# A sampled-softmax loss on one core: the vector engine's masks in the accumulating form, scores scaled by a power of two, x transposed by fours from tile 8, and the last dots behind the last minimum

## The chip, the cores and the metric

One core of a Trainium2 chip runs the program. The metric is the device time of one launch in microseconds. The engines are TensorE (PE; its weight loads are PEld), VectorE (DVE), ScalarE (ACT), GpSimd (POOL) and SyncE (SP). Each runs its own list of instructions in order, and they wait for each other on semaphores. Everything is fp32 data (fp32r is the same data in the form in which TensorE takes it).

## The reference

```
inputs = front_emb[movie_id]                     # 2048 x 64, a gather by row
true_w, true_b = after_emb[labels], after_bias[labels]      # labels: 2048 target ids
samp_w, samp_b = after_emb[sampled_ids], after_bias[sampled_ids]   # 1024 x 64, 1024
true_logits    = sum(inputs * true_w, -1) + true_b
sampled_logits = inputs @ samp_w.T + samp_b                 # 2048 x 1024
# both minus the log of the expected count of their id (a log-uniform sampler)
hits = sampled_ids[None, :] == labels[:, None]
sampled_logits = where(hits, sampled_logits - 1e9, sampled_logits)
logits = concat([true_logits[:, None], sampled_logits], 1)
loss   = logsumexp(logits, 1) - logits[:, 0]
```

## The kernel before, in words

The 2048 rows of the batch are 16 tiles of 128. GpSimd fetches all embedding rows by indirect DMAs of 128 rows each (`gather`, L221), 40 in all, one behind the other: 8 for the sampled weights (`w_rows`), 16 for the inputs (`x_rows`), 16 for the rows of the labels (`t_rows`). TensorE turns the weights in four quarters (`turn_w`, L242), the split correction terms (`turn_b`, L249) and the inputs in groups of tiles (`turn_x`, L258, groups in `X_GROUPS`), by multiplying with an identity. ScalarE copies each turned piece out of PSUM (`raise_w` L318, `raise_x` L323, and L346, L351 for the corrections), VectorE stores the rounding rest beside it (`lower_w` L389, `lower_x` L404), so that one tile's scores are six matmuls of 512 columns (`score`, L277 to L279: high part, low part, correction; twice). The scores are negated, so that a minimum is the row's maximum. `keep_busy` (L264) are matmuls whose result nobody reads.

For each tile t VectorE runs `mask_and_reduce` (L494; "the minimum" below): scores plus mask, written back to PSUM, and the row's minimum into `lowest`. ScalarE then runs `exps` (L327): the exponentials with their row sum. Three slots of two PSUM banks hold the scores of three tiles, so the scores of tile t wait for the exponentials of tile t-3. The mask of a tile is 1e9 where a sampled id equals the row's label. Eight of the sixteen are made by ScalarE in two instructions (`square` L308, `hit` L313), eight by VectorE in one (`make_mask` L384). VectorE makes its first two between the third and the fourth quarter of the weights, two more beside the first inputs, and the other four in the loop over tiles, behind tiles 1, 3, 5 and 7.

Behind tiles 10, 12 and 14 VectorE runs `dot` on four tiles of labels each (a product L508 and a sum L510). After the last tile ScalarE takes the logarithms of the sums (L367), VectorE combines them, does the last four tiles' dots one by one (L504), and after two small ScalarE steps the loss goes out.

The order on each engine is the order in which the code is written; nothing plans it. Semaphores that matter below: `w_turned`, `b_turned`, `x_turned` and `logits_ok` are raised by TensorE's last matmul of a step, `x_high_ok` and `exp_ok` by ScalarE, `xT_ok`, `lowest_ok` and `dve_mask` by VectorE.

## Time and profile before

| | us |
|---|---|
| median of 3 runs | 95.75 |
| lowest and highest | 94.65, 96.03 |
| the profiled execution | 95.29 |
| its span, first to last instruction | 93.5 |
| busy: DVE, PE, ACT, POOL | 44.6, 41.3, 42.2, 39.3 |

The profiled execution's own time is 1.79 us above its span. No engine is busy for half of the span, so the busy times alone don't tell what ends last. A start and a length in us are given for each instruction of the trace; a row with "x2" merges neighbours. The bracket at the end of a row is the idle time of that engine just before it, and the operation that ended it; "remote" and "issue" there mean that the profile shows nothing that did.

### The profile page before, as it was taken

Reading aid. Unit: us, or ns where it says so; the run is one execution under the profiler, and the core shown is the slowest. Engines: PE = TensorE matmul, PEld = TensorE weight load, DVE = VectorE, ACT = ScalarE, POOL = GpSimd, SP = SyncE. Lnnn points to the kernel's source line nnn. Section 1 sums busy time; section 2 is a strip of 40 time slices with the busy share of each in tenths; the row PEclk is TensorE's granted clock in tenths of the full one; section 3 lists DMA queues with packets and bytes.
Section 4 is the critical chain, followed back from the end, with each engine's and each line's share of the span. In section 5 each row is a group of like instructions: output and inputs, shape, how many; then the busy total and the mean of one; then the engine's idle time right before and its main releaser. Section 6 shows DMA issues by size and latency. Waiting matters only on the chain.

```text
span 93.5 us, 603 instructions
## 1 busy us (share of the span) xinstructions
PE 41.3 (44%) x137; PEld 27.9 (30%) x137; DVE 44.6 (48%) x129; ACT 42.2 (45%) x69; POOL 39.3 (42%) x48
## 2 busy tenths in 40 slices
PE   0006798200153980000000993029998779867000
PEld 0003635000112740000000771027775557544000
DVE  4888867001311200000501000796999959999560
ACT  5079588001105200000003300499898999987621
POOL 3487777787777788777777800000000000000000
PEclk9999999955555555555555559755799999999985
DMA  1722220111101111110111100000000000000000
GB/s 21 210 58 57 55 58 18 28 28 28 28 14 28 28 28 29 29 25 19 28 29 29 29 14 0 0 0 0 0 0 0 4 7 0 0 0 0 0 0 4
DMA packets 1716, 2.17 MB, mean 23 GB/s; under 512 B 945, under 2 KB 945, under 8 KB 1713
## 3 DMA queue, kind: packets, MB, share of 16 engines
q0 software_dynamic: 1280, 1.59, 7.7%
q1 hardware_dynamic: 432, 0.55, 2.2%
q8 instruction: 1, 0.02, 0.1%
q14 instruction: 3, 0.02, 0.1%
HBM read 2.13 MB, written 0.01 MB: 23 GB/s over the span
## 4 chain that ended last, share of the span: by engine, by line
another core or an unknown queue 41%; ACT 30%; issue 8%; DVE 8%; DMA 4%; POOL 3%; PE 3%; DVEq 0%
ACT psum L327 13%; ACT masks L308 6%; ACT masks L313 6%; DVE psum L494 4%; POOL w_rows L221 3%; ACT xT L323 3%; DMA w_rows<-after_twice,rows 3%; DMA id_cols<-ids 2%; ACT wT_high L318 1%; DVE masks L384 1%; PE psum L277 1%; PE psum L242 1%; ACT b_parts L351 1%; PE psum L279 1%
## 5 line engine op out<-in xcount | busy, mean ns | idle before, releaser
L277 PE MATMUL psum<-wT_high,xT 128*128 128x512 f32 x32 | 16.6, 517 | 35.2 <-issue 24.5
L494 DVE CUSTOM_DVE_ANT_0 psum<-psum,masks 128x1024 f32<-128x1024 f32 x16 | 19.5, 1233 | 21.3 <-issue 13.5
L277 PEld LDWEIGHTS psum<-wT_high,xT 128*128 128x128 f32 x32 | 7.6, 236 | 40.0 <-issue 38.8
L327 ACT ACTIVATE psum<-psum,lowest 128x1024 f32<-128x1024 f32 x16 | 17.2, 1076 | 2.3 <-DVE lowest L494 2.1
L221 POOL DMA_INDIRECT x_rows<-front,rows x16 | 15.6, 977 | 4.9 <-issue 4.9
L221 POOL DMA_INDIRECT t_rows<-after,rows x16 | 15.1, 944 | 4.9 <-issue 4.9
L323 ACT ACTIVATE xT<-psum 64x256 fp32r<-64x256 f32 (+1 forms) x9 | 3.1, 350 | 29.3 <-remote 27.4
L278 PE MATMUL psum<-wT_low,xT 128*128 128x512 f32 x32 | 15.0, 470 | 0.0
L279 PE MATMUL psum<-b_parts,ones 128*128 128x512 f32 x32 | 14.9, 467 | 0.0
L308 ACT ACTIVATE masks<-sample_ids,neg_label 128x1024 f32<-128x1024 int32 x8 | 9.2, 1144 | 3.2 <-DMA sample_ids<-sample_row 3.2
L404 DVE SCALAR_TENSOR_TENSOR xT<-psum,xT 64x256 fp32r<-64x256 f32 (+1 forms) x9 | 3.5, 388 | 12.9 <-issue 10.8
L221 POOL DMA_INDIRECT w_rows<-after_twice,rows x8 | 7.7, 967 | 3.8 <-issue 2.1
L313 ACT ACTIVATE masks<-masks,ln_big 128x1024 f32<-128x1024 f32 x8 | 9.2, 1147 | 0.0
L279 PEld LDWEIGHTS psum<-b_parts,ones 128*128 128x128 f32 x32 | 7.5, 235 | 2.0
L278 PEld LDWEIGHTS psum<-wT_low,xT 128*128 128x128 f32 x32 | 7.6, 238 | 1.2
L242 PE MATMUL psum<-ident,w_rows 128*128 128x128 f32 x8 | 2.5, 407 | 8.4 <-DMA w_rows<-after_twice,rows 8.3
L384 DVE TENSOR_SCALAR masks<-sample_ids,label 128x1024 f32<-128x1024 int32 x8 | 5.9, 752 | 0.2
L389 DVE TENSOR_TENSOR wT_low<-psum,wT_high 128x256 fp32r<-128x256 f32 x4 | 1.6, 421 | 7.3 <-issue 7.3
L318 ACT CAST wT_high<-psum 128x256 fp32r<-128x256 f32 x4 | 1.5, 366 | 7.5 <-remote 6.6
L264 PE MATMUL psum<-ones 128*128 128x512 f32 x9 | 4.7, 659 | 0.0
L258 PE MATMUL psum<-ident,x_rows 128*64 128x128 f32 x16 | 3.8, 312 | 1.0 <-DMA x_rows<-front,rows 1.0
L242 PEld LDWEIGHTS psum<-ident,w_rows 128*128 128x128 f32 x8 | 1.1, 189 | 10.2 <-issue 7.7
(79 smaller groups left out, 33.8 us busy)
## 6 DMA issues: line engine op xcount, KB each, us to landing
sample_ids<-sample_row SPq DMA_DIRECT2D x1, 512.0 KB, 4.0
x_rows<-front,rows POOLq DMA_INDIRECT x16
t_rows<-after,rows POOLq DMA_INDIRECT x16
w_rows<-after_twice,rows POOLq DMA_INDIRECT x8
id_cols<-ids SPq DMA_DIRECT2D x1, 20.0 KB, 1.6
out<-loss SPq DMA_DIRECT2D x1, 8.0 KB, 1.4
```

The source lines that it names most:

```text
L221: return pool.indirect_dma_start(dst, None, table, bass.IndirectOffsetOnAxis(ap=rows[:, col:col + 1], axis=0))
L242: m = nc.tensor.transpose(psum[:, q, i * P:(i + 1) * P], w_rows[:, 2 * q + i, 0:TWICE], ident[:, :])
L264: nc.tensor.matmul(psum[:, 7, :], ones[:, :], ones[:, 0:1].to_broadcast([P, BANK]), start=True, stop=True)
L277: nc.tensor.matmul(o, x, wT_high[:, part], start=True, stop=False)
L278: nc.tensor.matmul(o, x, wT_low[:, part], start=False, stop=False)
L279: m = nc.tensor.matmul(o, ones[:, :], b_parts[:, part], start=False, stop=True)
L308: nc.scalar.activation(masks[:, t, :], sample_ids[:, :], ACT.Square, bias=neg_label[:, t:t + 1], scale=1.0).then_inc(act_square, 1)
L313: nc.scalar.activation(masks[:, t, :], masks[:, t, :], ACT.Exp, bias=ln_big[:, 0:1], scale=-256.0).then_inc(act_mask, 1)
L323: nc.scalar.mul(xT[0:EMBED, x_cols(g)], psum[0:EMBED, x_bank(g), 0:n], -1.0).then_inc(x_high_ok, 1)
L327: nc.scalar.activation(logits(t), logits(t), ACT.Exp, bias=lowest[:, t:t + 1], scale=-1.0, accum_out=sums[:, t:t + 1]).then_inc(exp_ok, 1)
L384: V.tensor_scalar(masks[:, t, :], sample_ids[:, :], label[:, t:t + 1], -NEG_INF, ALU.is_equal, ALU.mult).then_inc(dve_mask, 1)
L494: V.tensor_tensor_reduce(out=logits(t), in0=logits(t), in1=masks[:, t, :], scale=1.0, scalar=3e38, op0=ALU.add, op1=ALU.min, accum_out=low ...
```

## The change

VectorE's masks are now made with an accumulator: `is_equal` against the label and, as the second operation, a sum along the row into a new tensor `hits` that nothing reads. The mask is then 1.0 in place of 1e9. So that it still outweighs every score, inputs and corrections are multiplied by `SHRINK`, 2 to the power -30, when they leave PSUM, and the minimum multiplies by 2 to the power 30 again with its `scale`. ScalarE's masks lose their bias (`ln_big`) and are 1.0 too. The ids that VectorE compares are a float copy, which ScalarE makes at the start.

The masks of VectorE move: one ahead of the first quarter's rest, one beside the first inputs, the other six in the loop. The inputs of tiles 8 to 15 are turned, raised and lowered in two groups of four tiles, in place of four groups of two, and TensorE turns a group at other places between the scores. The dots of the first eight tiles are one pair of instructions behind tile 11, those of tiles 8 to 11 come behind the last minimum.

```diff
--- before.py
+++ after.py
@@ -15,19 +15,21 @@
 TILES = BATCH // P
-NEG_INF = -1e9
 BANK = 512
+SHRINK = 2.0 ** -30
-X_GROUPS = [(0, 1), (1, 2)] + [(t, t + 2) for t in range(2, TILES, 2)]
+X_GROUPS = [(0, 1), (1, 2), (2, 4), (4, 6), (6, 8), (8, 12), (12, 16)]
 ACT_MASKS = (0, 1, 2, 5, 8, 10, 12, 14)
 BATCHED = 12
-T_GROUPS = [(0, 4), (4, 8), (8, 12), (12, 13), (13, 14), (14, 15), (15, 16)]
+T_GROUPS = [(0, 8), (8, 12), (12, 13), (13, 14), (14, 15), (15, 16)]
+BATCHES = 2
@@ -146,7 +149,7 @@
         def group_of(t):
-            return t if t < 2 else t // 2 + 1
+            return t if t < 2 else t // 2 + 1 if t < 8 else t // 4 + 3
@@ -292,13 +296,13 @@
+            turned_behind = {1: 2, 2: 3, 4: 4, 6: 5, 9: 6}
             for t in range(TILES):
-                if t % 2 == 0 and 2 <= t < TILES - 2:
-                    turn_x(group_of(t + 2))
                 pe.wait_ge(xT_ok, group_of(t) + 1)
                 score(t)
-                if t == 0:
-                    turn_x(group_of(2))
+                if t in turned_behind:
+                    turn_x(turned_behind[t])
@@ -310,8 +314,7 @@
                 act.wait_ge(act_square, ACT_MASKS.index(t) + 1)
-                nc.scalar.activation(masks[:, t, :], masks[:, t, :], ACT.Exp, bias=ln_big[:, 0:1],
-                                     scale=-256.0).then_inc(act_mask, 1)
+                nc.scalar.activation(masks[:, t, :], masks[:, t, :], ACT.Exp, scale=-256.0).then_inc(act_mask, 1)
@@ -320,7 +323,7 @@
                 n = x_cols(g).stop - x_cols(g).start
-                nc.scalar.mul(xT[0:EMBED, x_cols(g)], psum[0:EMBED, x_bank(g), 0:n], -1.0).then_inc(x_high_ok, 1)
+                nc.scalar.mul(xT[0:EMBED, x_cols(g)], psum[0:EMBED, x_bank(g), 0:n], -SHRINK).then_inc(x_high_ok, 1)
@@ -328,6 +331,7 @@
             act.wait_ge(row_in, 16)
+            nc.scalar.copy(sample_f[:, :], sample_ids[:, :]).then_inc(sample_f_ok, 1)
             act.wait_ge(labels_ok, 1)
@@ -343,12 +347,12 @@
             act.wait_ge(b_turned, 2)
-            nc.scalar.copy(b_parts[0:2, 0:BANK], psum[0:2, 4, :]).then_inc(b_low_ok, 1)
+            nc.scalar.mul(b_parts[0:2, 0:BANK], psum[0:2, 4, :], SHRINK).then_inc(b_low_ok, 1)
             square(5)
             act.wait_ge(b_turned, QUARTERS)
-            nc.scalar.copy(b_parts[0:2, BANK:], psum[0:2, 5, :]).then_inc(b_high_ok, 1)
+            nc.scalar.mul(b_parts[0:2, BANK:], psum[0:2, 5, :], SHRINK).then_inc(b_high_ok, 1)
             raise_x(1)
@@ -356,10 +360,11 @@
                        9: (square, 14), 10: (hit, 14)}
+            raised_behind = {1: 3, 3: 4, 6: 5, 9: 6}
             for t in range(TILES):
                 exps(t)
-                if t % 2 == 0 and t + 4 < TILES:
-                    raise_x(group_of(t + 4))
+                if t in raised_behind:
+                    raise_x(raised_behind[t])
                 if t in between:
@@ -381,8 +386,8 @@
             def make_mask(t):
-                V.tensor_scalar(masks[:, t, :], sample_ids[:, :], label[:, t:t + 1], -NEG_INF, ALU.is_equal,
-                                ALU.mult).then_inc(dve_mask, 1)
+                V.tensor_scalar(masks[:, t, :], sample_f[:, :], label[:, t:t + 1], None, ALU.is_equal, ALU.add,
+                                accum_out=hits[:, t:t + 1]).then_inc(dve_mask, 1)
@@ -401,12 +406,11 @@
                 n = x_cols(g).stop - x_cols(g).start
-                V.scalar_tensor_tensor(xT[EMBED:, x_cols(g)], psum[0:EMBED, x_bank(g), 0:n], -1.0,
+                V.scalar_tensor_tensor(xT[EMBED:, x_cols(g)], psum[0:EMBED, x_bank(g), 0:n], -SHRINK,
                                        xT[0:EMBED, x_cols(g)].bitcast(f32), ALU.mult, ALU.subtract).then_inc(xT_ok, 1)
             V.memset(ones[:, :].bitcast(f32), 1.0).then_inc(dve_consts_ok, 1)
-            V.memset(ln_big[:, :], math.log(-NEG_INF))
             dve.wait_ge(limits_ok, 1)
@@ -470,20 +474,18 @@
+            dve.wait_ge(sample_f_ok, 1)
+            make_mask(DVE_MASKS[0])
             lower_w(0)
             lower_w(2)
-            dve.wait_ge(row_in, 16)
-            make_mask(DVE_MASKS[0])
-            make_mask(DVE_MASKS[1])
             split_b(3, 4)
             lower_x(0)
-            make_mask(DVE_MASKS[2])
+            make_mask(DVE_MASKS[1])
             lower_x(1)
-            make_mask(DVE_MASKS[3])
@@ -492,7 +494,7 @@
                 V.tensor_tensor_reduce(out=logits(t), in0=logits(t), in1=masks[:, t, :],
-                                       scale=1.0, scalar=3e38, op0=ALU.add, op1=ALU.min,
+                                       scale=1.0 / SHRINK, scalar=3e38, op0=ALU.add, op1=ALU.min,
                                        accum_out=lowest[:, t:t + 1]).then_inc(lowest_ok, 1)
@@ -509,27 +511,27 @@
-            masks_made = 4
             dve.wait_ge(pool_consts_ok, 1)
+            lowered_behind = {1: 2, 2: 3, 4: 4, 7: 5, 10: 6}
+            masked_behind = {1: DVE_MASKS[2], 3: DVE_MASKS[3], 5: DVE_MASKS[4], 6: DVE_MASKS[5], 8: DVE_MASKS[6],
+                             11: DVE_MASKS[7]}
+            dotted_behind = {11: 0, 15: 1}
             for t in range(TILES):
                 mask_and_reduce(t)
-                if t == 0:
-                    lower_x(group_of(2))
-                if t % 2 and t + 3 < TILES:
-                    lower_x(group_of(t + 3))
-                if masks_made < len(DVE_MASKS) and t % 2:
-                    make_mask(DVE_MASKS[masks_made])
-                    masks_made += 1
-                if t in (10, 12, 14):
-                    dot((t - 10) // 2)
+                if t in lowered_behind:
+                    lower_x(lowered_behind[t])
+                if t in masked_behind:
+                    make_mask(masked_behind[t])
+                if t in dotted_behind:
+                    dot(dotted_behind[t])
             link(V.tensor_tensor(base[:, :], base[:, :], log_count[:, SAMPLE_TILES:], ALU.add))
-            dve.wait_ge(dot_ok, BATCHED // 4)
+            dve.wait_ge(dot_ok, BATCHES)
             V.tensor_tensor(gap[:, 0:BATCHED], base[:, 0:BATCHED], dots[:, 0:BATCHED], ALU.subtract).then_inc(gap_ok, 1)
-            for k in range(BATCHED // 4, len(T_GROUPS)):
+            for k in range(BATCHES, len(T_GROUPS)):
                 dot(k)
```

The order on TensorE behind the first scores (wT_high, wT_low and b_parts are a tile's three factors; x_rows are inputs that are turned), before:

```order
L277 MATMUL psum<-wT_high,xT 128x512
L278 MATMUL psum<-wT_low,xT 128x512
L279 MATMUL psum<-b_parts,ones 128x512
L277 MATMUL psum<-wT_high,xT 128x512
L278 MATMUL psum<-wT_low,xT 128x512
L279 MATMUL psum<-b_parts,ones 128x512
L258 MATMUL psum<-ident,x_rows 64x128 x2
L277 MATMUL psum<-wT_high,xT 128x512
```

and now:

```order
L281 MATMUL psum<-wT_high,xT 128x512
L282 MATMUL psum<-wT_low,xT 128x512
L283 MATMUL psum<-b_parts,ones 128x512
L281 MATMUL psum<-wT_high,xT 128x512
L282 MATMUL psum<-wT_low,xT 128x512
L283 MATMUL psum<-b_parts,ones 128x512
L281 MATMUL psum<-wT_high,xT 128x512
L282 MATMUL psum<-wT_low,xT 128x512
L283 MATMUL psum<-b_parts,ones 128x512
L262 MATMUL psum<-ident,x_rows 64x128 x2
```

The scores of tile 1 now follow those of tile 0 directly; the turning of tiles 2 and 3 stood between them and comes behind both. Both pieces begin within tile 0: before with its first half, now with its second.

The order on VectorE from the last rest of the weights to the first minima (wT_low, xT: rests; b_cols, b_split: corrections; `ISA psum,lowest` is the minimum and the row below it its accumulator), before:

```order
L384 TENSOR_SCALAR masks<-sample_ids,label 128x1024 x2
...
L404 SCALAR_TENSOR_TENSOR xT<-psum,xT 64x128
L384 TENSOR_SCALAR masks<-sample_ids,label 128x1024
L404 SCALAR_TENSOR_TENSOR xT<-psum,xT 64x128
L384 TENSOR_SCALAR masks<-sample_ids,label 128x1024
L494 ISA psum,lowest<-psum,masks 128x1024
L494 ISA lowest 128x1
L404 SCALAR_TENSOR_TENSOR xT<-psum,xT 64x256
L494 ISA psum,lowest<-psum,masks 128x1024
```

and now:

```order
L389 TENSOR_SCALAR masks,hits<-sample_f,label 128x1024
L394 TENSOR_TENSOR wT_low<-psum,wT_high 128x256 x2
...
L409 SCALAR_TENSOR_TENSOR xT<-psum,xT 64x128
L389 TENSOR_SCALAR masks,hits<-sample_f,label 128x1024
L409 SCALAR_TENSOR_TENSOR xT<-psum,xT 64x128
L496 ISA psum,lowest<-psum,masks 128x1024
L496 ISA lowest 128x1
L496 ISA psum,lowest<-psum,masks 128x1024
L496 ISA lowest 128x1
L409 SCALAR_TENSOR_TENSOR xT<-psum,xT 64x256
L389 TENSOR_SCALAR masks,hits<-sample_f,label 128x1024
```

Four masks stood ahead of the first minimum, two stand there now; one of them is ahead of the first two rests of the weights, and the third comes behind the second minimum.

At the end of the loop, before:

```order
L494 ISA psum,lowest<-psum,masks 128x1024
L494 ISA lowest 128x1
L508 TENSOR_TENSOR prod<-x_rows,t_rows 128x260
L510 TENSOR_REDUCE dots<-prod 128x4
L494 ISA psum,lowest<-psum,masks 128x1024
```

and now:

```order
L496 ISA psum,lowest<-psum,masks 128x1024
L496 ISA lowest 128x1
L496 ISA psum,lowest<-psum,masks 128x1024
L496 ISA lowest 128x1
L510 TENSOR_TENSOR prod<-x_rows,t_rows 128x260
L512 TENSOR_REDUCE dots<-prod 128x4
```

The dots that stood ahead of the last minimum stand behind it.

## Rows read from the trace of the kernel before

**Rows 1.** The chain that ended last: start us, us, what held it; its longest pieces

```profile
15.94 6.59 another core or an unknown queue
...
24.95 3.94 another core or an unknown queue
...
30.95 19.70 another core or an unknown queue
...
52.13 7.63 another core or an unknown queue
```

**Rows 2.** Timeline: TensorE's steps, and who waits for them (start us, us, ...)

```profile
15.40 0.44 PE L242 MATMUL psum<-ident,w_rows 128*128 128x128 f32 x2
...
22.55 0.37 ACT L318 CAST wT_high<-psum 128x256 fp32r<-128x256 f32 x1 [6.62 <-remote]
...
29.63 0.77 PE L277 MATMUL psum<-wT_high,xT 128*128 128x512 f32 x1 [2.67 <-ACT b_parts L351]
...
30.62 0.63 PE L279 MATMUL psum<-b_parts,ones 128*128 128x512 f32 x1
...
31.05 0.63 PE L258 MATMUL psum<-ident,x_rows 128*64 128x128 f32 x2
...
33.61 0.63 PE L279 MATMUL psum<-b_parts,ones 128*128 128x512 f32 x1
...
34.03 0.63 PE L258 MATMUL psum<-ident,x_rows 128*64 128x128 f32 x2
...
44.47 1.23 DVE L494 CUSTOM_DVE_ANT_0 psum<-psum,masks 128x1024 f32<-128x1024 f32 x1 [13.46 <-issue]
...
50.66 0.38 ACT L323 ACTIVATE xT<-psum 64x256 fp32r<-64x256 f32 x1 [19.72 <-remote]
...
59.07 1.23 DVE L494 CUSTOM_DVE_ANT_0 psum<-psum,masks 128x1024 f32<-128x1024 f32 x1 [7.58 <-remote]
59.78 0.38 ACT L323 ACTIVATE xT<-psum 64x256 fp32r<-64x256 f32 x1 [7.65 <-remote]
```

**Rows 3.** Timeline: gathers of GpSimd, and VectorE's masks beside them

```profile
13.45 1.16 POOL L221 DMA_INDIRECT x_rows<-front,rows  x1 [0.30 <-issue]
13.75 1.41 DVE L384 TENSOR_SCALAR masks<-sample_ids,label 128x1024 f32<-128x1024 int32 x2
...
17.52 0.94 POOL L221 DMA_INDIRECT x_rows<-front,rows  x1 [0.30 <-issue]
...
25.01 1.15 POOL L221 DMA_INDIRECT x_rows<-front,rows  x1 [0.30 <-issue]
...
52.69 0.94 POOL L221 DMA_INDIRECT t_rows<-after,rows  x1 [0.30 <-issue]
```

**Rows 4.** Timeline: VectorE and ScalarE in the loop over tiles

```profile
60.44 0.42 DVE L404 SCALAR_TENSOR_TENSOR xT<-psum,xT 64x256 fp32r<-64x256 f32 x1
60.89 0.75 DVE L384 TENSOR_SCALAR masks<-sample_ids,label 128x1024 f32<-128x1024 int32 x1
...
61.55 1.23 DVE L494 CUSTOM_DVE_ANT_0 psum<-psum,masks 128x1024 f32<-128x1024 f32 x1
...
62.19 1.14 ACT L313 ACTIVATE masks<-masks,ln_big 128x1024 f32<-128x1024 f32 x1
...
62.70 1.27 DVE L494 CUSTOM_DVE_ANT_0 psum<-psum,masks 128x1024 f32<-128x1024 f32 x1
...
63.23 1.07 ACT L327 ACTIVATE psum<-psum,lowest 128x1024 f32<-128x1024 f32 x1
...
85.69 0.43 DVE L508 TENSOR_TENSOR prod<-x_rows,t_rows 128x260 f32<-128x260 f32 x1
86.15 0.42 DVE L510 TENSOR_REDUCE dots<-prod 128x4 f32<-128x260 f32 x1
86.49 1.22 DVE L494 CUSTOM_DVE_ANT_0 psum<-psum,masks 128x1024 f32<-128x1024 f32 x1
```

**Rows 5.** Busy us of each engine from the third minimum to the last's end

```profile
61.55:87.72 26.17, 20.98 (x80) 15.04 (x80) 23.59 (x43) 24.00 (x40) 0.00 (x0) 0.91 0.00 1
```

More of the change, by code:

```diff
@@ L76, in log_uniform_loss @@
         ident = sb("ident", [P, P])
-        ln_big = sb("ln_big", [P, 1])
+        sample_f = sb("sample_f", [P, SAMPLES])
         w_rows = sb("w_rows", [P, SAMPLE_TILES, TWICE + 1])
@@ L119, in log_uniform_loss @@
         sums = sb("sums", [P, TILES])
+        hits = sb("hits", [P, TILES])
         log_sums = sb("log_sums", [P, TILES])
@@ L182, in log_uniform_loss @@
         logits_ok = sem("logits_ok")
+        sample_f_ok = sem("sample_f_ok")
         act_square = sem("act_square")
```

## The prediction, made before the result was known

> **What bounds the kernel now.** I read the chain of waits first. Four pieces of it are held by no operation that the profile knows: 6.59, 3.94, 19.70 and 7.63 us [rows 1], 37.9 of 93.5 us. The reader is to see in the timeline what they have in common [rows 2]. TensorE starts the last weight tiles at 15.40 and is through by 15.84; ScalarE, which waits for that, starts at 22.55. The scores of tile 0 end at 31.25 (30.62 + 0.63); their minimum starts at 44.47. The turning of tiles 2 and 3 ends at 31.68; ScalarE raises them at 50.66. Scores of tile 1: 34.24, used at 59.07. Tiles 4 and 5: 34.66, raised at 59.78. So what TensorE finishes is seen 7, 13, 19, 25 and 25 us late. The other way is prompt: TensorE's second half of tile 0 starts 0.15 us behind ScalarE's correction (28.91 + 0.57, by the bracket at 29.63). All of this lies beside GpSimd's 40 gathers, which go on at 1.25 us each (0.94 and 0.30 idle) to 53.63 [rows 3]. I do not know the mechanism; the rows show only that TensorE's completions arrive late, in the order of its instructions, until some 5 us behind the last gather.
>
> Then comes a stretch that works as written: from the third minimum, tile 2 at 61.55, to the last, tile 15 at 86.49 [rows 4]. In the 26.17 us to that one's end VectorE is busy 23.59 and ScalarE 24.00 [rows 5]: both nearly full, each waiting a little for the other. From the last minimum's start to the end of the span it is 7.0 us.
>
> **The change part by part.** The sum stands against the profiled execution's own 95.29 us (0.5% under the median of 95.75).
>
> *The masks' price.* The present form occupies VectorE for 0.66 us (60.89 to 61.55). The trace holds no mask with an accumulator. Bounds: 0.66, if it keeps its pace, and 1.37, a minimum's 1.23 and some 0.14 behind it. The nearest row is the minimum itself, 1024 fp32 elements with an accumulator, which takes 1.15 from start to start (61.55 to 62.70) [rows 4]. I take 1.15. The power of two changes a constant in instructions that exist already: nothing. The bias that ScalarE's masks lose is an operand, not an instruction: nothing; their 1.04 (62.19 to 63.23) stays.
>
> *Ahead of the stall.* ScalarE makes a float copy (some 1.05, by its mask of the same size), and VectorE's first mask (1.15) now stands ahead of the rests of the weights: up to 2.2 us later for the last weight quarter. The cover is ScalarE's 6.62 us of waiting at 22.55 [rows 2], which ends when TensorE's completion arrives. If lateness follows the gathers, as I assume, this costs nothing; without that cover it is 2.2.
>
> *The order on TensorE.* The scores of tile 1 no longer stand behind the turning of tiles 2 and 3. At the spacing of the late arrivals, 8.4 us from 50.66 to 59.07, tile 1's scores come at about 52.9, ahead of the end of the stall, and its minimum and exponentials are done inside it. The turning of tiles 2 and 3 then comes at 52.9 plus 6.2 (44.47 to 50.66), about 59.1, or earlier. Raise (0.38), rest (0.42) and scores (six matmuls of at most 0.43, 30.62 to 31.05) bring tile 2's minimum to between 59.5 and 62.5, against 61.55. GpSimd also ends some 0.5 us earlier, if the gathers at 13.45 and 25.01 lose their extra 0.22 and 0.21 beside the masks [rows 3]. I take 0.9 us earlier; the ends are -2.1 and +1.0.
>
> *From the third minimum on.* Five masks of 1.15 stand there in place of three of 0.66: +3.8 us of VectorE. Two groups of four tiles in place of groups of two: four rests in place of five, two of them some 0.27 longer: +0.2. Of three pairs of dots, 0.80 each (85.69 to 86.49), one is left, on twice the elements, about 1.35; the other stands behind the last minimum, beneath ScalarE's last exponentials (1.07 [rows 4]): -1.1. Sum +2.9 on an engine with 26.17 - 23.59 = 2.6 us of idle [rows 5]. If all of that idle took it up, +0.3; if none, +2.9. VectorE's idle there comes from waits for ScalarE's exponentials, which the masks do not move, and ScalarE and VectorE would now need 24 and 26.5 of the same stretch. I take +2.6.
>
> *Sum:* 95.29 - 0.9 + 2.6 = **97.0 us**, 1.3% above the median. The last exponentials and what follows are unchanged.
>
> *A rule against the row.* A gather beside masks takes 1.16 or 1.15 in place of 0.94 [rows 3]. The Trainium skill, SBUF — State Buffer, section "Who interferes with whom", says that a `tensor_scalar` without accumulator may use VectorE's second port and then shuts GpSimd out for a whole instruction, and that the accumulating form does not. By that rule a gather could lose a whole mask of 0.75, the trace shows 0.2; either way the gathers end about half a microsecond to 3 us sooner, and the forecast's -0.9 would become at most -2.1.
>
> **The rivals.**
>
> *The lateness goes* (chance 0.25). For it: the first late arrivals come behind the first large masks beside gathers, 13.75 to 15.16 [rows 3], while earlier gathers had no such mask beside them. Against it: behind the four masks of the head there is none up to the one at 60.89 [rows 4], and in that time the lateness grows from 13 to 25 us. Its time: turned weights at 15.84 plus 2.2 for the later head, about 1.4 for two raises and two rests, six matmuls at 0.43: the first minimum at about 22. Fifteen more at 2.12 (24.94 + 2.6 over 13 steps) put the last at 53.8; 7.0 to the end and 1.79 around the span make 62.6 us. If each tile waits longer for its scores than in the measured stretch, up to some 73 (0.7 us more per tile).
> The same page and section say that TensorE and ScalarE never wait for another engine's SBUF port. By that rule masks cannot be what holds TensorE's completions; no run here has shown it yet.
>
> *The lateness shrinks in part* (0.10): tile 2's minimum anywhere between 25 and 58, so 70 to 93 us.
>
> *VectorE becomes the bound* (0.20), the one on the slower side. Its place is the loop behind the stall, its price the whole +2.9 with tile 2's minimum at 62.5 (+1.0): 95.29 + 3.9 = 99.2 us. It decides when tile 2's scores come behind the end of the stall rather than at it, and no mask falls into a wait. For it: tile 2's turning now stands behind six more matmuls. Against it: the third mask lies inside the stall.
>
> *The accumulating form costs no more* (0.05): masks of 0.66 take 2.5 off, 94.5 us. Then the change has not left the old mode.
>
> **How the numbers follow.** The forecast, with 0.40, has a range of its own of 95 to 98.5. Of a change below 2%, 93.8 to 97.7, a measurement of this kernel cannot tell much: its three runs lie 1.4% apart. Faster by over 2%: the two rivals in which the lateness goes or shrinks, 0.35, and a little of the others, 0.36. Slower by over 2%: the third rival and the upper quarter of the forecast, 0.28. Within: 0.36. The point is that of the forecast, 97.0. The range has to take in the first rival, or a quarter of the chance lies outside: 60 to 99.5.
>
> **What would show it.** Right: VectorE's masks at 1.1 to 1.2 us; gathers at 0.94 throughout; a raise of ScalarE still starting many microseconds behind the transposes that it waits for; tile 1's minimum some 7 us ahead of tile 2's; from tile 2's minimum to tile 15's about 27.5 us in place of 24.9. Wrong: the chain without pieces of an unknown queue, or with the first minimum near 22 us, says that the masks held TensorE's completions; late arrivals that begin with the later masks say the same of their timing. Masks of 0.66 make the tail's term void.

## The result: slower by 7 to 8%, outside the forecast's range

| | before | after |
|---|---|---|
| median of 10 runs each, us | 95.42 | 102.56 |
| lowest and highest | 93.61, 96.03 | 101.60, 105.05 |
| the profiled execution's span | 93.5 | 100.8 |
| tile 2's minimum starts | 61.55 | 64.58 |
| last minimum starts | 86.49 | 93.76 |

The ratio is 1.083, with an interval of 1.076 to 1.091. The forecast was 97.0, within 2%, with a range up to 99.5. The last two lines hold the loss: 3.03 us ahead of tile 2's minimum, 4.24 from there to the last minimum, and nothing behind it (7.0 us to the end in both).

### The profile page after: what moved, and what is told of

It reads as the page before. It is cut to its first block, busy times and chain, and to the rows that moved or that the text cites. A ratio compares the mean times of both kernels' runs of the same rounds, so it can differ in the third digit from the quotient of the medians.

```text
span 100.8 us, 602 instructions
## 1 busy us (share of the span) xinstructions
PE 39.7 (39%) x137; PEld 26.6 (26%) x137; DVE 47.9 (47%) x132; ACT 42.6 (42%) x68; POOL 38.8 (38%) x48
## 4 chain that ended last, share of the span: by engine, by line
issue 31%; another core or an unknown queue 21%; DVE 19%; PE 13%; ACT 7%; DMA 4%; POOL 3%; DVEq 0%
DVE psum L496 8%; DVE masks L389 6%; ACT psum L330 4%; PE psum L281 3%; POOL w_rows L225 3%; DMA w_rows<-after_twice,rows 2%; PE psum L282 2%; PE psum L283 2%; DMA id_cols<-ids 2%; DVE xT L409 2%; PE psum L268 2%; PE psum L253 1%; PE psum L246 1%; DVE lowest L496 1%
## 5 line engine op out<-in xcount | busy, mean ns | idle before, releaser
L281 PE MATMUL psum<-wT_high,xT 128*128 128x512 f32 x32 | 15.8, 495 | 44.6 <-DVE xT L409 25.0
L496 DVE CUSTOM_DVE_ANT_0 psum<-psum,masks 128x1024 f32<-128x1024 f32 x16 | 19.5, 1235 | 23.8 <-remote 19.1
L281 PEld LDWEIGHTS psum<-wT_high,xT 128*128 128x128 f32 x32 | 7.0, 218 | 50.3 <-DVE xT L409 26.7
L225 POOL DMA_INDIRECT x_rows<-front,rows x16 | 15.1, 944 | 4.9 <-issue 4.9
L282 PE MATMUL psum<-wT_low,xT 128*128 128x512 f32 x32 | 14.2, 445 | 0.0
L283 PE MATMUL psum<-b_parts,ones 128*128 128x512 f32 x32 | 14.2, 444 | 0.0
L326 ACT ACTIVATE xT<-psum 64x256 fp32r<-64x256 f32 (+2 forms) x7 | 2.8, 402 | 25.4 <-remote 23.8
L389 DVE TENSOR_SCALAR_CACHE_REDUCE masks<-sample_f,label 128x1024 f32<-128x1024 f32 x8 | 10.2, 1276 | 0.1
L317 ACT ACTIVATE masks<-masks 128x1024 f32<-128x1024 f32 x8 | 8.4, 1052 | 0.0
L409 DVE SCALAR_TENSOR_TENSOR xT<-psum,xT 64x256 fp32r<-64x256 f32 (+2 forms) x7 | 3.2, 456 | 9.1 <-issue 6.8
L282 PEld LDWEIGHTS psum<-wT_low,xT 128*128 128x128 f32 x32 | 7.0, 220 | 0.9
```

Source lines behind the costliest of these rows:

```text
L225: return pool.indirect_dma_start(dst, None, table, bass.IndirectOffsetOnAxis(ap=rows[:, col:col + 1], axis=0))
L281: nc.tensor.matmul(o, x, wT_high[:, part], start=True, stop=False)
L282: nc.tensor.matmul(o, x, wT_low[:, part], start=False, stop=False)
L283: m = nc.tensor.matmul(o, ones[:, :], b_parts[:, part], start=False, stop=True)
L317: nc.scalar.activation(masks[:, t, :], masks[:, t, :], ACT.Exp, scale=-256.0).then_inc(act_mask, 1)
L389: V.tensor_scalar(masks[:, t, :], sample_f[:, :], label[:, t:t + 1], None, ALU.is_equal, ALU.add, accum_out=hits[:, t:t + 1]).then_inc(dve ...
```

## The profile after

The chain of waits (start us, us, what held it), against [rows 1]: the four longest pieces that no operation holds are still there, and their sum is 36.8 against 37.9 us ("issue" is time in which the engine waited for nothing that the profile shows).

```profile
17.20 11.06 issue
...
32.27 6.82 issue
39.38 15.49 another core or an unknown queue
...
56.33 3.47 another core or an unknown queue
```

The timeline of TensorE's steps and of who waits for them (start us, us, engine, ...), against [rows 2]:

```profile
16.57 0.64 PE L246 MATMUL psum<-ident,w_rows 128*128 128x128 f32 x2
...
28.26 0.37 ACT L321 CAST wT_high<-psum 128x256 fp32r<-128x256 f32 x1 [11.06 <-issue]
...
37.71 0.63 PE L283 MATMUL psum<-b_parts,ones 128*128 128x512 f32 x1
...
41.73 0.63 PE L283 MATMUL psum<-b_parts,ones 128*128 128x512 f32 x1
42.16 0.63 PE L262 MATMUL psum<-ident,x_rows 128*64 128x128 f32 x2
...
54.99 1.23 DVE L496 CUSTOM_DVE_ANT_0 psum<-psum,masks 128x1024 f32<-128x1024 f32 x1 [15.61 <-remote]
...
59.82 1.23 DVE L496 CUSTOM_DVE_ANT_0 psum<-psum,masks 128x1024 f32<-128x1024 f32 x1 [3.49 <-remote]
59.87 0.38 ACT L326 ACTIVATE xT<-psum 64x256 fp32r<-64x256 f32 x1 [19.86 <-remote]
...
61.14 0.42 DVE L409 SCALAR_TENSOR_TENSOR xT<-psum,xT 64x256 fp32r<-64x256 f32 x1
...
61.62 0.80 PE L281 MATMUL psum<-wT_high,xT 128*128 128x512 f32 x1 [18.83 <-DVE xT L409]
...
64.58 1.23 DVE L496 CUSTOM_DVE_ANT_0 psum<-psum,masks 128x1024 f32<-128x1024 f32 x1 [1.70 <-PE psum L283]
```

Here is the first loss. Tile 0's scores end at 38.3 and are seen at 55.0; tile 1's end at 42.4 and are seen at 59.8, in the same moment as the turning of tiles 2 and 3 behind them (done by 42.8, raised at 59.9). So minimum, rest, six matmuls at the lower clock (0.50 granted from 61.6 to 64.6) and tile 2's minimum follow each other behind that moment. Before, the raise of tiles 2 and 3 came at 50.66 and tile 1's scores last, at 59.07. Tile 2's scores were ready: TensorE had made them and tile 3's from 51.55 to 56.7, and its next scores, at 62.44, waited for exponentials:

```profile
62.44 0.77 PE L277 MATMUL psum<-wT_high,xT 128*128 128x512 f32 x1 [5.53 <-ACT psum L327]
```

The gathers, and a mask beside two of them, against [rows 3]: 0.94 or 0.95 from the sixth on (the first takes 1.10, as before), the last one 0.4 us sooner.

```profile
11.10 0.94 POOL L225 DMA_INDIRECT w_rows<-after_twice,rows  x1 [0.30 <-issue]
...
11.52 1.27 DVE L389 TENSOR_SCALAR_CACHE_REDUCE masks<-sample_f,label 128x1024 f32<-128x1024 f32 x1
...
12.35 0.95 POOL L225 DMA_INDIRECT w_rows<-after_twice,rows  x1 [0.30 <-issue]
...
52.30 0.94 POOL L225 DMA_INDIRECT t_rows<-after,rows  x1 [0.30 <-issue]
```

The stretch from the third minimum on, VectorE's and one of TensorE's rows, against [rows 4]:

```profile
68.15 1.28 DVE L389 TENSOR_SCALAR_CACHE_REDUCE masks<-sample_f,label 128x1024 f32<-128x1024 f32 x1
...
69.35 1.23 DVE L496 CUSTOM_DVE_ANT_0 psum<-psum,masks 128x1024 f32<-128x1024 f32 x1
...
77.11 0.68 DVE L409 SCALAR_TENSOR_TENSOR xT<-psum,xT 64x512 fp32r<-64x512 f32 x1
...
77.85 0.51 PE L281 MATMUL psum<-wT_high,xT 128*128 128x512 f32 x1 [3.19 <-DVE xT L409]
...
79.55 1.23 DVE L496 CUSTOM_DVE_ANT_0 psum<-psum,masks 128x1024 f32<-128x1024 f32 x1 [1.76 <-PE psum L283]
...
93.76 1.23 DVE L496 CUSTOM_DVE_ANT_0 psum<-psum,masks 128x1024 f32<-128x1024 f32 x1 [0.69 <-PE psum L283]
```

A mask takes 1.20 from start to start. TensorE has the inputs of tile 8 only when the first rest of four tiles is stored, behind tile 7's minimum; it idles 3.19 us for that, and VectorE then 1.76 for TensorE. The same stretch by busy time (stretch, its us, busy us of PE, PEld, DVE, ACT, POOL, granted clock), against [rows 5]:

```profile
64.58:94.99 30.41, 21.48 (x90) 15.48 (x88) 26.61 (x45) 23.45 (x37) 0.00 (x0) 0.98 0.00 1
```

VectorE is busy 26.61 in place of 23.59, 3.0 us more, and idle 3.80 in place of 2.58, 1.2 us more. That is the second loss, 4.2. The waits of TensorE's first matmul of a tile (us in all, times, longest), before and now, show what is new:

```profile
PE psum L277 <- ACT psum L327: 8.0, 6, 5.5
...
PE psum L281 <- DVE xT L409: 25.0, 4, 18.8
```

Before, TensorE waited for ScalarE's exponentials in the loop, and for no rest. Now it waits for VectorE's rests: 18.8 us ahead of the loop, then 1.26, 3.19 and 1.67 in it. The kernel before stores a rest with two minima between it and its first tile (with one for tiles 2 and 3); the changed one with one, and for tiles 2 and 8 with none.

## The experiments

"Release" below is the moment, near 59 to 60 us here, from which TensorE's completions arrive at once. Beside the runs below the kernel before gave medians of 95.3, 93.2, 95.6 and 94.3, and a ratio is to the one of the same measurement; a time set against the changed kernel's 102.6 was measured apart from it. Where no ratio is given, one of the two kernels scattered too much for an interval.

**The form alone, in both orders.** First the changed kernel with its old form of mask:

```diff
-                V.tensor_scalar(masks[:, t, :], sample_f[:, :], label[:, t:t + 1], None, ALU.is_equal, ALU.add,
-                                accum_out=hits[:, t:t + 1]).then_inc(dve_mask, 1)
+                V.tensor_scalar(masks[:, t, :], sample_f[:, :], label[:, t:t + 1], 1.0, ALU.is_equal, ALU.mult).then_inc(dve_mask, 1)
```

> The changed kernel with one edit: VectorE's masks without the accumulator (is_equal, then times 1.0). Theory A (the form costs only its own length): a mask occupies VectorE 0.66 us in place of 1.20, five of them stand behind the late arrivals, so about 2.7 us less, 99.9 us; TensorE's completions arrive as late as in the changed kernel, the first minimum near 55. Theory B (masks through the second port hold TensorE's completions, or the accumulating ones do): the first minimum moves by many microseconds, towards the 44.5 of the kernel before.

> The changed kernel with VectorE's masks in the form without an accumulator, once more, for an interval: it gave 95.7 and 98.6. Theory F, the form costs its 0.45 us for each of the five masks behind the third minimum and little else: 99 to 100.5, or 1.04 to 1.055 of before. Rival H, the form also sets how late TensorE's completions come: first minimum again near 32 us, 96 to 97.

It gave 95.7 and 98.6, and in four more runs 95.3, 97.9, 98.6 and 100.9, a median of 98.2. Between the third and the last minimum lie 27.1 and 26.0 us, against 29.2: 2.1 to 3.2 for five masks that are 0.54 shorter each (0.66, as in [rows 4], against 1.20). So in the loop the form costs about its length. The whole difference, 4.3 us, is more. The two profiles have the first minimum at 32.5 and 42.5; the five that share the changed head and the accumulating form have it between 43.0 and 55.0. Arrivals scatter by 10 us and more from profile to profile, so whether the form also makes them later stays open. Then the form alone, with the power of two, in the order before:

```diff
-                V.tensor_scalar(masks[:, t, :], sample_ids[:, :], label[:, t:t + 1], -NEG_INF, ALU.is_equal,
-                                ALU.mult).then_inc(dve_mask, 1)
+                V.tensor_scalar(masks[:, t, :], sample_f[:, :], label[:, t:t + 1], None, ALU.is_equal, ALU.add,
+                                accum_out=hits[:, t:t + 1]).then_inc(dve_mask, 1)
...
```

> The kernel before with the masks' form alone: accumulating masks, float copy of the ids, power of two; every order, group and dot as before. Theory A (the form costs its length only): three masks of 1.20 in place of 0.66 behind the late arrivals, 1.6 us more, 97.0 us, and TensorE's completions late as before (first minimum at 44.5, third at 61.5). Theory B (the form, or the copy and the longer mask in the head, delay TensorE's completions): the first minimum near 55 and the time above 99.

> The kernel before with the accumulating masks and the scaled scores alone, once more, for an interval: it gave 97.1, 1.017 of before. Theory F, three masks behind the third minimum cost 0.5 us each, 1.5 in all: ratio 1.01 to 1.02. Rival H, the form moves the first minimum from 44.5 to 52 and later ones with it: 1.02 to 1.04.

97.1, 1.017 of before (1.009 to 1.025), and 97.2, 1.030 (1.015 to 1.046). Its stretch behind the third minimum, in the columns of the last fence:

```profile
62.76:89.51 26.75, 19.82 (x83) 13.55 (x80) 25.06 (x47) 22.60 (x38) 0.00 (x0) 1.00 0.00 1
```

VectorE has 1.5 us more work and 0.9 less idle than in [rows 5]: in the order before, that part of the idle does take the masks up, more than the forecast had counted on (0.3 of 2.9). From the third to the last minimum it is 25.5 us in place of 24.9. The rest lies ahead: tile 2's minimum comes 1.2 later, 0.54 for the longer mask in front of it and 0.67 for tile 1's scores, at 59.74. By the medians the form costs 1.6 to 1.8 of the 7.1 us. The first minimum came at 52.1 and 52.2, as the rival H expected, against 44.5 in the one profile of the kernel before; the second ratio lies in H's range, the first in that of theory F. These runs do not decide between them.

**TensorE's order at the front, and the groups of four.** Three kernels: by twos to the end; tiles 2 and 3 turned behind tile 0's scores; and both.

```diff
-X_GROUPS = [(0, 1), (1, 2), (2, 4), (4, 6), (6, 8), (8, 12), (12, 16)]
...
+X_GROUPS = [(0, 1), (1, 2)] + [(t, t + 2) for t in range(2, TILES, 2)]
...
```

> Changed: the changed kernel with inputs turned, raised and lowered by twos up to the end; masks, dots and the order at the front stay. Theory X, the groups of four cost in the stretch behind the third minimum (TensorE waits 3.2 us for the rests of tiles 8 to 11, the minimum of tile 8 then 1.8 us for its scores): third to last minimum 29.2 falls to about 27.5, time 100.5 to 101.5. Rival V, VectorE's own work sets that stretch: one more rest, 0.2 to 0.4 us more, 102.5 to 103. Tile 2's minimum near 64.6 under both.

101.9 (99.8 to 102.1). Tile 2's minimum stays late, at 63.55, and from there to the last one it is 29.7, not 27.5. VectorE's waits only moved, from tile 8 to tiles 14 and 15: 30.97 - 27.16 leaves 3.8 us of idle, as with the groups of four.

```profile
63.55:94.52 30.97, 23.24 (x90) 16.54 (x88) 27.16 (x47) 23.60 (x39) 0.00 (x0) 0.92 0.00 1
```

In the profiled execution theory X fell. One run of the four took 99.8 in place of 101.8 to 102.1; it was not profiled, and what it did otherwise is not shown.

```diff
-            turned_behind = {1: 2, 2: 3, 4: 4, 6: 5, 9: 6}
+            turned_behind = {0: 2, 2: 3, 4: 4, 6: 5, 9: 6}
-            lowered_behind = {1: 2, 2: 3, 4: 4, 7: 5, 10: 6}
+            lowered_behind = {0: 2, 2: 3, 4: 4, 7: 5, 10: 6}
```

> Changed: the changed kernel with tiles 2 and 3 turned behind tile 0's scores again (in place of behind tile 1's), and their rest stored behind the first minimum, as in the kernel before. Theory Q, the place in TensorE's queue decides: ScalarE's raise of tiles 2 and 3 is seen ahead of tile 1's scores, so that tile 0's exponentials, queued behind it, are done inside the stall and tile 2's scores can stand ready at the release; tile 2's minimum at 61.5 to 62.5 in place of 64.6, time 99.5 to 100.5. Rival A, the lateness of the arrivals themselves (the first minimum at 55 in place of 44.5) moves the start of the tail: the raise comes at the release anyway, 102 to 103.

102.3 (101.8 to 102.8). So the time is that of rival A, but the mechanism of theory Q is there in its timeline, and so is what ate the gain:

```profile
49.14 0.38 ACT L326 ACTIVATE xT<-psum 64x256 fp32r<-64x256 f32 x1 [19.78 <-remote]
...
61.40 1.23 DVE L496 CUSTOM_DVE_ANT_0 psum<-psum,masks 128x1024 f32<-128x1024 f32 x1
...
75.49 0.79 PE L281 MATMUL psum<-wT_high,xT 128*128 128x512 f32 x1 [3.68 <-DVE xT L409]
...
78.46 1.23 DVE L496 CUSTOM_DVE_ANT_0 psum<-psum,masks 128x1024 f32<-128x1024 f32 x1 [3.02 <-PE psum L283]
```

The raise comes 10.7 us sooner and tile 2's minimum at 61.40, 3.2 sooner. All arrivals of this execution are earlier (the first minimum at 42.95 in place of 54.99), so the 10.7 are not the edit's alone. But the raise follows the first minimum by 6.2 us, here and in the next kernel as in [rows 2], where in the three profiles with the changed order it comes behind tile 1's scores, at 59.4 to 59.9. In the loop TensorE idles 3.68 us for the first rest of four tiles, and the next matmul takes 0.79 in place of 0.51: its granted clock is at the lower level, 0.50, from there to about 81.5. The minimum of tile 8 waits 3.02 in place of 1.76, and 31.8 us lie between third and last minimum.

> Changed: the changed kernel with both of the last two edits together: tiles 2 and 3 turned behind tile 0's scores, and inputs by twos to the end. Only the masks' form, their places and the dots' places are then other than before. Theory J, the two places hide each other: turning ahead brought tile 2's minimum to 61.4, and the groups of four then held TensorE idle from 71.8 to 75.5 and at the half clock behind it; without them the gain stays: third to last minimum 27 to 28.5, time 98 to 99.5, or 1.03 to 1.05 of before. Rival M, the masks' places and dots set the stretch and TensorE's order does not matter: 101.5 to 102.5.

100.0 (98.6 to 100.8), 1.053 of before (1.009 to 1.096): above the 98 to 99.5 of theory J, below rival M. The raise of tiles 2 and 3, the third minimum, and the stretch behind it:

```profile
54.87 0.38 ACT L326 ACTIVATE xT<-psum 64x256 fp32r<-64x256 f32 x1 [20.48 <-remote]
...
62.27 1.23 DVE L496 CUSTOM_DVE_ANT_0 psum<-psum,masks 128x1024 f32<-128x1024 f32 x1
...
62.27:93.18 30.91, 22.23 (x82) 15.68 (x82) 27.15 (x49) 23.94 (x41) 0.00 (x0) 0.89 0.00 1
```

Tile 2's minimum is 2.3 us sooner than in the changed kernel; the last one, at 91.95, is 29.7 behind it, not the 27 to 28.5 of theory J. So the two edits together gain some 2.5 us, all ahead of the third minimum, and neither alone gained anything that counts: turning ahead gains it and loses it again with the groups of four, groups of two alone do not touch it. Against the kernel with the new form alone, 97.2 beside the same before, 2.8 us are left, and the profiles put them into the loop: 29.7 in place of 25.5. What differs there are the places of masks, dots, turnings, raises and rests. VectorE's idle is 3.8 us again, against 1.7 with the form alone, and TensorE waits for rests five times, 8.0 us in all, where with the form alone it waits for exponentials only. The suspicion is the late rests, then; no run moved them alone.

**What holds TensorE's completions.** Four kernels. Without the nine matmuls that nobody reads, first the changed one, then the one before:

```diff
-            keep_busy(2)
...
-            keep_busy(4)
...
-            keep_busy(3)
```

> The changed kernel without the nine matmuls whose result nobody reads (keep_busy). Theory G (TensorE's completions are held as long as GpSimd's gathers run, however many there are): the first minima come as late, the release stays at 59.8 us, the time stays within 1% of 102.5. Theory N (each TensorE instruction's completion costs some 0.7 us or more while the gathers run, one behind the other): 18 instructions less (a weight load and a matmul each), so the last weight quarter arrives some 12 us earlier, at 16 to 18 in place of 28.3, and the first minimum at 40 to 43 in place of 55; more tiles are through at the release, 90 to 97 us.

98.1 and 101.4, above the 90 to 97 of theory N. ScalarE got the last weight tiles at 16.65 in place of 28.26, and the first minimum was at 36.1; but the turning of tiles 2 and 3, through at 24.2, was raised at 57.7.

> Changed: the kernel before, without its nine matmuls whose result nobody reads. Theory N, completions are handed over one TensorE instruction at a time while gathers run: first minimum at about 35 us in place of 44.5, and the minima of tiles 1 and 2 inside the stall; tile 3's then stands at the release near 59 and the time falls by 2 to 4 us, to 91.5 to 93.5. Rival, nothing but the release counts: 95.4, within 1. Rival, the matmuls that went kept the clock up for the weights' turning: up to 1 us more.

91.6 (91.5 to 91.7), where the kernel before gave 91.6 to 95.9. VectorE's timeline:

```profile
23.25 1.23 DVE L491 CUSTOM_DVE_ANT_0 psum<-psum,masks 128x1024 f32<-128x1024 f32 x1 [3.76 <-issue]
...
52.61 1.23 DVE L491 CUSTOM_DVE_ANT_0 psum<-psum,masks 128x1024 f32<-128x1024 f32 x1 [14.32 <-remote]
59.63 1.23 DVE L491 CUSTOM_DVE_ANT_0 psum<-psum,masks 128x1024 f32<-128x1024 f32 x1 [5.74 <-PE psum L279]
```

The first minimum is 21 us sooner, far ahead of the 35 of theory N, the third inside the stall at 52.61, the fourth at 59.63. So the lateness grows along TensorE's instructions, which is the direction of theory N, but one more tile ahead of the release is all that leaving out the nine buys. Whether their number counts or their time is not shown.

The changed kernel without the gathers of label rows (its dots multiply the inputs with themselves):

```diff
-                    gather(t_rows[:, t, :], after, LAB + t).then_inc(t_in[k], 16)
```

> The changed kernel without the 16 gathers of the label rows (the dots multiply the input rows with themselves, so the loss is another one). Theory G (held while gathers run): the last gather ends at 33.3 in place of 53.2, the release comes at about 40 in place of 59.8, and the time is about 82.5 us. Theory N (a price for each TensorE instruction whatever GpSimd does): the first minimum stays near 55 and the time within 2 us of 102.5.

79.6 and 83.9. The last gather starts at 32.34, and two minima follow at 37.43 and 38.69, the third at 43.44: the release came 22 us sooner, the last gather 20. Wider rows, 516 bytes each (labels likewise):

```diff
-                    gather(x_rows[:, t, 0:EMBED], front, MOV + t).then_inc(x_in[g], 16)
+                    gather(x_rows[:, t, :], front, MOV + t).then_inc(x_in[g], 16)
```

> Changed: the rows that are fetched for inputs and labels have 129 elements (516 bytes, as the weights' rows have) in place of 64 and 65 (256 and 260 bytes); the number of gathers stays 40. Theory S, it is the short rows: with the weights' rows TensorE's completions were prompt, so they become prompt throughout; first minimum at 22 to 27 us in place of 55, time 62 to 72 us. Theory G, any row fetch on GpSimd holds them: TensorE's late hand-offs stay, released behind the last gather near 59 us, time 102 us or within 2 of it. If a row's bytes set how long the transfers go on, the release comes later and the time is up to 106.

101.4 (101.2 to 103.5). Last gather 52.27, raise of tiles 2 and 3 at 59.43: twice the bytes of a row did not move the release.

**Gathers spaced out.** Two kernels from the order before, the first without the nine matmuls, the second with them:

```diff
                 for t in range(a, b):
+                    if t > 0:
+                        pool.wait_ge(lowest_ok, t)
                     gather(t_rows[:, t, :], after, LAB + t).then_inc(t_in[k], 16)
```

> Changed: the kernel before without its nine idle matmuls, and the 16 gathers of label rows, in place of running back to back from 33.6 to 54, each wait for one more minimum of VectorE (the first for none). Theory G, only gathers that run back to back hold TensorE's completions: they are released behind the last gather of the inputs near 37 us and stay prompt, one gather per tile lies beside the loop: time 71 to 78 us. Rival P, every gather holds them for its own part: each minimum's scores come late by a gather's 1.25 us or more, 85 to 95. Rival R, gathers hold nothing and the release came from elsewhere: 91.6, as without the spacing.

> The kernel before without its idle matmuls and with spaced gathers of label rows once more, beside the changed kernel with the same two edits: 76 to 77, or 0.80 to 0.82 of before on the same chip.

> Changed: the kernel before with spaced gathers of label rows, its nine idle matmuls kept. Theory G, the end of the gathers that run back to back (near 36 us) sets the release, and the number of TensorE's instructions in front matters little: 76 to 78. Theory N, each of the nine delays the arrivals by some 1 us, so that tile 0's minimum does not come inside the stall and the second gather of labels waits for it: 80 to 86. Rival: the spacing gains nothing without the other edit, 92 or more.

76.5, 0.809 of before (0.790 to 0.827); 75.6, 0.802 (0.796 to 0.809); with the nine matmuls 76.4, 0.812 (0.804 to 0.820). The first one's timeline, GpSimd, ScalarE and VectorE:

```profile
35.89 0.95 POOL L221 DMA_INDIRECT t_rows<-after,rows  x1 [0.30 <-issue]
...
40.36 0.38 ACT L322 ACTIVATE xT<-psum 64x256 fp32r<-64x256 f32 x1 [11.91 <-remote]
...
41.89 1.23 DVE L493 CUSTOM_DVE_ANT_0 psum<-psum,masks 128x1024 f32<-128x1024 f32 x1
...
43.45 0.94 POOL L221 DMA_INDIRECT t_rows<-after,rows  x1 [3.33 <-DVE lowest L493]
...
67.68 1.22 DVE L493 CUSTOM_DVE_ANT_0 psum<-psum,masks 128x1024 f32<-128x1024 f32 x1
```

The last gather of the unbroken row starts at 35.89, the release is at 40.4, and the 14 gathers beside the loop hold little: third to last minimum 25.8, against 24.9 in [rows 4]. With the nine matmuls the first minimum is at 34.3, without them at 24.9 and 26.1, and the time differs by 1%: theory G. Next, the changed kernel with both edits:

> Changed: the changed kernel without its nine idle matmuls, and its 16 gathers of label rows each behind one more minimum, as in the kernel that gave 76.5 from the order before. Theory T, the loss is the change's own, VectorE's 2.9 us of added work and 1.2 of added waiting, and up to 3 where tile 2's turning stands later in TensorE's queue: 80.5 to 84, or 1.05 to 1.10 of the spaced kernel in the order before. Rival L, the loss came out of the late completions alone: 76.5 to 78.5, or 1.00 to 1.03 of it.

82.9 (82.8 to 84.1), 0.881 of before (0.874 to 0.888), where the order before with the same edits gave 75.1 to 76.2 on the same chip: 7.3 us between the medians. In the profiles, of executions of 84.1 and 76.2, the third minimum is at 43.96 against 41.54, and third to last are 31.2 against 25.8. Theory T holds: the loss is the change's own, with the release at 40 as with the release at 60. Last, in the order before and without the nine matmuls, the inputs of tiles 10 to 15 fetched behind minima too, each ahead of a label gather:

```diff
+            first = 10
...
+                    pool.wait_ge(lowest_ok, max(t, 1))
+                    u = first + t
+                    if u < TILES:
+                        gather(x_rows[:, u, 0:EMBED], front, MOV + u).then_inc(x_in[group_of(u)], 16)
                     gather(t_rows[:, t, :], after, LAB + t).then_inc(t_in[k], 16)
```

> Changed: the kernel before without its idle matmuls; the inputs of tiles 10 to 15 are fetched behind the first six minima too, each just ahead of one gather of label rows. So 18 gathers run back to back in place of 24 or more, and about two per tile lie beside the first six tiles of the loop. Theory G, the stretch of gathers back to back sets the release: it comes near 32 us in place of 40, and 68 to 72 us come out if two gathers per tile leave TensorE's completions prompt. Rival D, two per tile are back to back again (2.5 us of gathers to 2.1 us of a tile): the completions are late through those tiles, 76 to 84.

71.3 (71.3 to 72.1), 0.760 of before (0.754 to 0.766): the fastest kernel here, a quarter below the kernel before. ScalarE's, GpSimd's and VectorE's timeline:

```profile
34.39 0.38 ACT L325 ACTIVATE xT<-psum 64x256 fp32r<-64x256 f32 x1 [7.69 <-remote]
...
38.81 0.94 POOL L221 DMA_INDIRECT x_rows<-front,rows  x1 [3.42 <-DVE lowest L496]
...
46.51 1.26 DVE L496 CUSTOM_DVE_ANT_0 psum<-psum,masks 128x1024 f32<-128x1024 f32 x1
...
49.07 1.14 POOL L221 DMA_INDIRECT t_rows<-after,rows  x1 [0.31 <-issue]
```

From 38.81 to 50.2 nine gathers run back to back beside the loop, and no minimum of that stretch waits more than 0.8 us for its scores. In the head 22 gathers run in one row, to 31.6, and tiles 4 and 5, turned by 23.5, are raised at 34.39. So it is not any two gathers in a row that hold completions: nine beside the loop did not, 22 in the head did.

## Why the prediction was wrong

*What bounds the kernel.* Right. The release follows the gathers, not the masks: without label gathers, and with spaced ones, it moved with the end of the row. The rival in which the lateness goes with the masks' form (0.25) did not happen: every kernel here with the accumulating form and the gathers in one row has the late arrivals.

*The masks' price.* 1.20 measured, 1.15 taken.

*Ahead of the stall, 0.* ScalarE waited 11.06 us for the last weight tiles in place of 6.62; the copy and the earlier mask lay under that. The term held as far as the runs show: with the changed head and tiles 2 and 3 turned ahead, tile 2's minimum came at 62.27, with the head before and the same form at 62.76 and 62.90.

*The order on TensorE, -0.9: the step that failed.* It said that tile 1's scores "come at about 52.9, ahead of the end of the stall, and its minimum and exponentials are done inside it". They came at 59.8, with the turning of tiles 2 and 3. That turning was close to what was forecast, 59.9 against 59.1, 0.8 later; but tile 1's minimum now stood between it and the rest, 0.9 more, and the six matmuls took 2.96 to the minimum, not 2.58. So tile 2's minimum came at 64.58, 2.1 above the upper end of the step: 3.0 later than before, where 0.9 earlier was forecast. I had taken the first minimum (44.47) as fixed and the spacing of arrivals (8.4 us in [rows 2]) for a property of a tile. In the profiles of kernels with the same head and the same masks the first minimum lies anywhere between 43.0 and 55.0; what decides is what still stands in TensorE's queue at the release, and the change had put six matmuls ahead of the turning. With that place undone, tile 2's minimum was at 61.40 and 62.27. With it kept, the two other profiles have 63.5, so that about 1 us of the 3.0 may belong to the late arrivals of this one execution.

*From the third minimum on, +2.6: the work right, the waits wrong.* Added work of VectorE forecast 2.9, measured 3.0. But I let a little of its idle take that up, reading the idle as waits for ScalarE alone, and took the new places of the rests as free. The idle grew by 1.2 instead: TensorE now waits for the rests, 6.1 us in the loop where it waited for none, and VectorE then for TensorE's scores. The groups of four alone are not the cause, since with groups of two the idle is the same 3.8; that the rests are stored too late for TensorE fits all the profiles, but was not tested alone. In the spaced kernels it is the same again, VectorE 26.8 busy and 5.6 idle against 23.8 and 3.2 (stretches of 32.4 and 27.0 us).

*The rivals.* "VectorE becomes the bound", 99.2 at 0.20, had the sign and the place. It was short by the same two terms: +1.0 for tile 2, where 3.0 came, and +2.9 for the loop, where 4.2 came. What stood against it, the third mask inside the stall, did not come true: that mask starts at 61.59, behind the release. Nor is VectorE the bound: it idles more than before.

*The rule against the row.* The Trainium skill, SBUF — State Buffer, section "Who interferes with whom", leaves the form of `tensor_scalar` that writes out its accumulator out of the instructions that take the port pair shared with GpSimd. The trace agrees: 0.94 for the gathers beside VectorE's masks, where [rows 3] had 1.16, and 1.28 for one of them again with the old form in the changed kernel. By that rule and by the rows the gathers end sooner, and they do, but by 0.4 us only, and nothing came of it.

Open stays how the gathers hold the completions. The runs show that the lateness grows along TensorE's instructions and ends 3 to 7 us behind a long row of gathers; no run shows the path between them.

## What to carry to other kernels

Where a stall ends for all at once, look for what is queued behind it and in which order, and do not extrapolate arrivals inside it: the work that chains up behind the release is the cost of an edit there. Before idle is counted as room for added work, ask whether the edit itself makes new waits: here it made TensorE wait for VectorE. Two edits that each undo part of a loss may show nothing singly, so try them together. And when the chain names a wait that nothing in the profile explains, spend the first experiment on it: spacing out gathers was worth 18 us here, 23 with more of them spaced and the nine matmuls left out, the whole change 7.

## What was not expected of the hardware

- Forty indirect gathers in one row delay TensorE's completions by up to 33 us (tiles 2 and 3 turned by 24.2 and raised at 57.7, in the changed kernel without the nine matmuls), while ScalarE's to TensorE stay prompt [rows 2]. Nine gathers in a row beside a running loop delayed no minimum by more than 0.8 us.
- The lateness grows along TensorE's instructions: nine matmuls fewer brought the first minimum from 44.5 to 23.3, in the changed kernel from 55.0 to 36.1, with spaced gathers from 34.3 to 24.9 and 26.1.
- A mask with accumulator occupies VectorE for 1.20 us, one without for 0.66, at 128x1024.
